# A mixture-of-experts stage with its tile loop one step deeper, routing matmuls moved, and closing norms regrouped

## The edit

- Tile loop: `turn_h` and `down_tile` each run one iteration later than before (tile j's down projection, copy and store come two iterations behind its gate and up, and `turn_h` stands in front of `gate_up_tile`). The ring of 6 fetch buffers and the order of SyncE's issues stay.
- Routing: the counts and positions of the first batch stand in front of the second shared gate-up, those of the later batches in front of the last shared down projection; on VectorE some products of the shared experts move behind the routing.
- GpSimd adds the kept shared part of groups 0, 1 and 3 to `X`, after all rows are spread and before it gathers batch 1.
- Closing norms: two units overlap on VectorE (`begin_unit`, `end_unit`), and ScalarE scales both halves of a unit.
- Takes inside the loop: they begin 9 instead of 8 tiles into the next batch, at 4 per 3 tiles instead of 5 per 4.

```diff
 ALL_E = EXPERTS + SHARED
...
 SLOT_TILES = tuple((P * TOP_E * (hi - lo) + EXPERTS * (P - 1)) // P for lo, hi in BATCHES)
-RING, STORES, GATHERS, LAG = 6, 4, 8, 8
+RING, STORES, GATHERS, LAG = 6, 4, 8, 9
 EMB = 33
...
 FREQ = 10.0
...
         arrived = [sem(f"arrived{r}") for r in range(RING)]
...
         fetched = [sem(f"fetched{r}") for r in range(GATHERS)]
-        taken = sem("taken")
+        taken, based = sem("taken"), sem("based")
         x_turned, x_ready, gated, silued, h_ready, h_turned, hT_ready, downed, y_ready = (sem(f"tile_{n}") for n in (
...
         grouped = lambda x: x.rearrange("p i (g e) -> p i g e", g=GROUPS_E)
...
                 bring_batch(0)
...
                     spread_batch(b)
+                for b, (lo, hi) in enumerate(BATCHES):
+                    pool.wait_ge(spread[b], 16 * TOP_E * (hi - lo))
+                pool.wait_ge(added, 2 * len(EARLIER))
+                pool.wait_ge(taken, pairs_until(0))
+                for g in EARLIER:
+                    for i in range(2):
+                        x = m.X[:, 4 * g + 2 * i:4 * g + 2 * i + 2, :].rearrange("p i d -> p (i d)")
+                        pool.tensor_tensor(x, x, m.XT[:, i, g * BANK:(g + 1) * BANK], ALU.add).then_inc(based, 1)
                 for b in range(1, LAST + 1):
...
 
...
 
...
                 gate_up(0, EARLIER[0], 0)
-                gate_up(1, EARLIER[0], 1)
                 t.wait_ge(narrowed, 3)
...
                 positions(EARLY)
+                gate_up(1, EARLIER[0], 1)
+                owners_of(EARLY)
                 gate_up(2, EARLIER[1], 0)
-                owners_of(EARLY)
                 gate_up(3, EARLIER[1], 1)
...
                 down(1)
+                positions(LATE)
                 down(2)
-                positions(LATE)
                 owners_of(LATE)
...
                 XB, GB, TB, DB = 0, 2, 4, 6
...
                 t.wait_ge(prod_done, SHARED * len(EARLIER))
...
                 t.wait_ge(m.experts_loaded, 16 * LOADS)
-                for j in range(-2, ALL + 1):
+                for j in range(-2, ALL + 2):
                     if j + 2 < ALL:
                         turn_x(j + 2)
+                    if 1 <= j < ALL + 1:
+                        turn_h(j - 1)
                     if 0 <= j + 1 < ALL:
                         gate_up_tile(j + 1)
-                    if 0 <= j < ALL:
-                        turn_h(j)
-                    if j == 1:
+                    if j == 2:
                         t.wait_ge(offsets_set, LAST + 1)
-                    if j >= 1:
-                        down_tile(j - 1)
+                    if j >= 2:
+                        down_tile(j - 2)
                 t.wait_ge(x_ready, ALL)
...
                 t.wait_ge(hT_ready, ALL)
...
                         a.wait_ge(left[j % STORES], nth(j - STORES, STORES))
...
 
-                for j in range(-2, ALL + 1):
+                for j in range(-2, ALL + 2):
                     if j + 2 < ALL:
...
                         silu_tile(j + 1)
-                    if j >= 1:
-                        y_copy(j - 1)
+                    if j >= 2:
+                        y_copy(j - 2)
                 for h in range(SHARED):
...
                 load_table(a, m, ACT.Sqrt)
-                for u in range(UNITS):
-                    norm_root(a, m, s, u)
-                    norm_second(a, m, s, u)
+                for u in range(UNITS + 1):
+                    if u < UNITS:
+                        norm_root(a, m, s, u)
+                    if u >= 1:
+                        norm_second(a, m, s, u - 1)
+                        x = m.X[:, 2 * u - 2, :]
+                        a.activation(x, x, ACT.Identity, bias=s.shift[:, u - 1, 0:1], scale=s.rstd[:, u - 1, 0:1]).then_inc(s.normed_first, 1)
 
...
             def _(v):
...
                     dve.wait()
...
                         multiply_shared(4)
-                        multiply_shared(5)
                     v.tensor_tensor(MASK[:, of, :], rest[:, of, 0:EXPERTS], masked[:, of, 0:EXPERTS], ALU.not_equal).then_inc(masks, 1)
...
                 def count_tiles(b):
...
                 v.wait_ge(m.ebias_loaded, 16)
...
                 route(*BATCHES[0])
-                multiply_shared(0)
                 count_tiles(0)
...
                 own_tiles(0)
+                multiply_shared(0)
+                own_offsets(0)
                 multiply_shared(1)
-                own_offsets(0)
                 route(BATCHES[1][0], TILES)
+                multiply_shared(5)
                 for b in LATE:
...
                 for b in LATE:
...
                     if b < 0:
...
                     since = pairs_until(b - 1) if b else 0
-                    return min(pairs_until(b), since + max(0, (j - FIRST[b + 1] - LAG) * 5 // 4))
+                    return min(pairs_until(b), since + max(0, (j - FIRST[b + 1] - LAG) * 4 // 3))
 
                 done = 0
-                for j in range(-1, ALL):
-                    if j >= 0:
-                        h_copy(j)
+                for j in range(-1, ALL + 1):
+                    if j >= 1:
+                        h_copy(j - 1)
                     if j + 1 < ALL:
                         multiply(j + 1)
-                    if j >= 0:
+                    if 0 <= j < ALL:
                         shares(j)
+                        if done == pairs_until(0) < due(j):
+                            v.wait_ge(based, 2 * len(EARLIER))
                         while done < due(j):
...
 
-                def finish_unit(u):
-                    x, g = m.X[:, 2 * u:2 * u + 2, :], u // 2
-                    if g in LATER:
+                def begin_unit(u):
+                    if u // 2 in LATER:
                         v.wait_ge(down_done, 2 * len(EARLIER) + u % 2 + 1)
-                        shared = m.PS[:, 4 + u % 2, :]
-                    else:
-                        shared = m.XT[:, u % 2, g * BANK:(g + 1) * BANK]
-                    v.tensor_tensor(x, shared.rearrange("p (i d) -> p i d", i=2), x, ALU.add).then_inc(s.summed, 1)
-                    v.wait_ge(s.summed, u + 1)
+                        x = m.X[:, 2 * u:2 * u + 2, :]
+                        dve.chain(v.tensor_tensor(x, m.PS[:, 4 + u % 2, :].rearrange("p (i d) -> p i d", i=2), x, ALU.add))
                     norm_sum(v, dve, m, s, u, None)
+
+                def end_unit(u):
                     norm_scale(v, dve, s, u)
-                    norm_first(v, m, s, u)
 
...
                 v.wait_ge(taken, pairs_until(LAST - 1))
-                finish_unit(0)
+                begin_unit(0)
+                begin_unit(1)
+                end_unit(0)
                 for h in range(SHARED):
                     multiply_shared(SHARED * len(EARLIER) + h)
-                    finish_unit(1 + h)
-                finish_unit(3)
+                    begin_unit(2 + h)
+                    end_unit(1 + h)
                 for n in range(pairs_until(LAST - 1), len(pairs)):
...
                         if i == BATCHES[LAST][0]:
-                            finish_unit(4)
-                            finish_unit(5)
+                            end_unit(3)
+                            begin_unit(4)
+                            begin_unit(5)
+                            end_unit(4)
+                            end_unit(5)
                         if i % 2:
                             v.wait_ge(taken, n + 1)
-                            finish_unit(i // 2)
+                            begin_unit(i // 2)
+                            end_unit(i // 2)
 
...
 def build(nc, d):
```

## The computation

```python
        masked = jnp.where(smask, sfc, 0.0)
        _, topk_idx = jax.lax.top_k(masked, TOP_K)
        tw = jnp.take_along_axis(scores, topk_idx, axis=1)
        tw = tw / (tw.sum(-1, keepdims=True) + 1e-20)
        tw = (tw * SCALE).astype(xf.dtype)
        combine = jnp.zeros((T, E), xf.dtype).at[jnp.arange(T)[:, None], topk_idx].add(tw)

        def expert_step(acc, inp):
            gu, dn, c = inp
            g = xf @ gu[:I].T
            u = xf @ gu[I:].T
            o = jax.nn.silu(g) * u @ dn.T
            return (acc + c[:, None] * o, None)
        routed, _ = jax.lax.scan(expert_step, jnp.zeros_like(xf), (experts_gate_up, experts_down, combine.T))
        sh = jax.nn.silu(xf @ shared_gate_w.T) * (xf @ shared_up_w.T)
        shared_out = sh @ shared_down_w.T
        return (routed + shared_out).reshape(b, s, h)
...
    x = _layernorm(x + _L1_ffn_ref(...), axis=-1)
```

## The kernel as it stood

| what | value |
| --- | --- |
| median of 3 runs | 1054.45 us |
| the profiled execution's own time | 1053.92 us |
| its span | 1052.1 us |
| TensorE busy | 819.9 us (78%) |
| VectorE busy | 681.6 us (65%) |
| GpSimd busy | 416.0 us (40%) |
| ScalarE busy | 406.2 us (39%) |
| first matmul of the tile loop | 684.3 us from the span's start |
| last matmul of the tile loop starts | 1003.4 us from the span's start |
| start of the last norm's scaling on ScalarE | 1048.07 us from the span's start |

### Its profile

How to read it: one execution, slowest core, us unless ns; L and a number is a source line. 1 busy time by engine, 2 the same in 40 slices (tenths; PEclk the granted TensorE clock), 3 DMA queues, 4 the chain that set the end, 5 groups by cost and what they waited for, 6 DMA issues and landing times. The chain is left out here.

```text
span 1052.1 us, 13195 instructions
## 1 busy us (share of the span) xinstructions
PE 819.9 (78%) x3469; PEld 555.1 (53%) x3469; DVE 681.6 (65%) x1586; ACT 406.2 (39%) x978; POOL 416.0 (40%) x346
## 2 busy tenths in 40 slices
PE   7795788607781877865976879899989999999960
PEld 2343333203330664633544665588868888887840
DVE  4897698999899765846796574563225232335576
ACT  5463411320130445424012343255545555555531
POOL 0630537464656400110256101577737300046663
PEclk9898988957995998979996988999999999999985
DMA  7000000000020051000997191368868655578843
GB/s 263 1 1 16 0 0 1 1 0 0 0 81 0 31 175 45 1 0 1 362 409 282 47 424 58 111 209 258 258 191 247 208 164 161 162 215 245 252 140 110
DMA packets 88960, 134.90 MB, mean 128 GB/s; under 512 B 14104, under 2 KB 72280, under 8 KB 87610
## 3 DMA queue, kind: packets, MB, share of 16 engines
q1 hardware_dynamic: 79154, 108.45, 30.2%
q0 software_dynamic: 9216, 25.18, 7.8%
q10 hardware_dynamic: 520, 0.43, 0.2%
HBM read 68.87 MB, written 65.14 MB: 127 GB/s over the span
## 5 line engine op out<-in xcount | busy, mean ns | idle before, releaser
L2121 PE MATMUL PS<-EW,ex_xgT 128*128 x756 | 196.4, 382 | 0.6 <-ACT ex_xgT L2187 0.2
L2353 DVE COPY IV<-PS 128x128 f32<-128x128 f32 x189 | 55.1, 292 | 183.9 <-PE PS L2128 179.5
L1999 POOL DMA_INDIRECT IV<-outputs,ex_row x96 | 92.8, 966 | 163.9 <-DMA outputs<-zeros 112.9
L2121 PEld LDWEIGHTS PS<-EW,ex_xgT 128*128 128x128 f32 x756 | 129.4, 191 | 12.0 <-issue 2.0
L1991 POOL DMA_INDIRECT sorted<-X,ex_row x96 | 97.6, 1017 | 87.0 <-DVE ex_row L2271 58.3
L2134 PE MATMUL PS<-EW,IV 128*128 x378 | 113.0, 381 | 0.0
L2199 ACT ACTIVATE zeros<-PS 128x256 f32<-128x256 f32 x189 | 72.6, 384 | 50.5 <-PE PS L2134 50.5
L2193 ACT ACTIVATE IV<-PS 128x128 f32<-128x128 f32 x189 | 52.5, 278 | 84.7 <-PE PS L2121 84.7
L2106 PE MATMUL PS<-ident,ex_xg 128*128 128x128 f32 x378 | 73.3, 276 | 5.6 <-DMA ex_xg<-sorted 5.4
L2187 ACT ACTIVATE ex_xgT<-PS 128x256 f32<-128x256 f32 x189 | 71.5, 378 | 12.6 <-PE PS L2106 12.3
L2106 PEld LDWEIGHTS PS<-ident,ex_xg 128*128 128x128 f32 x378 | 52.4, 142 | 28.2 <-DMA ex_xg<-sorted 10.5
(11 more groups left out here) (393 smaller groups left out, 1710.0 us busy)
## 6 DMA issues: line engine op xcount, KB each, us to landing
ex_xg<-sorted SPq DMA_DIRECT2D x189, 128.0 KB, 2.6
outputs<-zeros SPq DMA_DIRECT2D x189, 128.0 KB
sorted<-zeros SPq DMA_DIRECT2D x2, 6656.0 KB, 40.4
EW<-in_experts SPq DMA_DIRECT2D x8, 1536.0 KB, 20.9
sorted<-zeros SPq DMA_DIRECT2D x1, 11776.0 KB, 48.3
XT<-in_xT SPq DMA_DIRECT2D x4, 512.0 KB, 8.5
X<-in_x SPq DMA_DIRECT2D x4, 512.0 KB, 5.5
out<-X SPq DMA_DIRECT2D x4, 512.0 KB, 2.9
```

Of the source, the lines that this page charges most:

```text
L1999: pool.indirect_dma_start(YG[:, n % GATHERS, :], None, m.outputs[b][:, :], bass.IndirectOffsetOnAxis(ap=row[:, i, k:k + 1], axis=0)).then_ ...
L2121: ins = t.matmul(m.PS[:, GB + j % 2, 0:D], XGT[:, j % 2, k, :], weights_of(j, k * D), start=k == 0, stop=k == KD - 1)
L2353: v.tensor_copy(HGT[:, j % 2, :], m.PS[:, 4 + j % 2, 0:P]).then_inc(hT_ready, 1)
```

## Forecast, written ahead of the run

The prediction took TensorE, packed at 1.63 us a tile, to bound the loop, with late fetches making it wait. Sum: 1054.4 + 24 (loop) - 14 (head and tail) = about 1064 us, range 1045 to 1080.

## On the chip

Run time went up by 2.4%.

The changed kernel takes 1082.17 us (median of 4 runs, 1079.17 to 1086.01), the kernel before beside it 1055.49 us. The ratio is 1.0245, with a 95% interval of 1.0216 to 1.0273: slower by about 26 us. The profiled execution took 1080.22 us and its span is 1078.4 us, 26.3 us more than before.

The account below looks back on a forecast made before the run.

Parts of the forecast that it names:

- the lead of the fetches: Tile loop: each fetch is issued one 1.63 us period later, leaving 2.28 us instead of 3.91 us until its transpose.
- a deeper loop cannot shorten a packed TensorE: Tile loop: TensorE's matmuls already run back to back, one tile every 1.63 us, so more depth gains nothing there.
- the price of the late fetches: Tile loop: a tile costs about a third of the shortfall more, 11 + 19 = 30 us, net plus 24 us.
- 6 us of waits that were there before: Tile loop: about 6 us of waits for fetches already in the kernel before, taken off the 30 us.
- The way to the other side: Tile loop: fetches land at 2.1 to 2.3 us, the loop keeps 1.63 us, about 1044 us; faster by over 0.2%: 0.24.
- The head: Ahead of the tile loop: counts no longer stand behind a down projection; spreading and loop start some 3.5 us earlier.
- The tail: Closing takes and norms: gains of 5 us for the first four units, 2 us for the next three, up to 4 us for gathers.
- the slower loop: Closing takes: a slower loop leaves the gathers further ahead, a gain of up to 4 us.

## Looking back

### Why the prediction was right in its direction and wrong in its size

The forecast was 1064 us, slower by some 10 us; measured are 1082.17 us against 1055.49, and in the traces 26.3 us more.

**The main cause of the loss is the lead of the fetches.** SyncE issues the fetch of tile j+7 behind the store of tile j. With the down projection one iteration later that store, and with it the fetch, comes one period of 1.63 us later, and the fetch has 2.28 us until its transpose instead of 3.91 (2.28 is what the trace shows where nothing is late). This step of the prediction held. In the tile loop, 357.5 us long instead of 320.5, the transposes' weight loads now wait 39.9 us for fetched tiles instead of 10.5. A seventh fetch buffer, which gives the 3.9 us back and changes nothing else, took the changed kernel from 1082 to 1047.02 us, and 34 of the loop's 37 us came back; a fifth buffer instead of a sixth in the kernel before, which takes the same period away and changes nothing else, made it 1093.07 us; and putting the loop alone back, with GpSimd's adds, the takes and the moved counts left as changed, gave 1043.85 us.

**That a deeper loop cannot shorten a packed TensorE** also held: with the lead restored the deep loop is 323.4 us, the old one with the rest of the change 318.2 us, and the loop of the kernel before 320.5 us.

**The step that failed: the price of the late fetches.** The prediction took the median landing time of a stretch, took a third of what it exceeds the lead by as the loss per tile (because fetch, transpose and store close a circle over three iterations), and summed to 30 us, 24 us net of 6 us of waits that were there before. Measured are 37.1 us. The medians went down (2.4 us in batch 0, 2.7 us from 925 to 1003 us), which alone should have made the loss smaller than forecast. What the medians hide is the spread. The clearest stretch is 870 to 925 us, where no rows are spread or gathered, and where the median, 2.2 us before, lies below the lead, so that the prediction's way of pricing gives no loss: the windows view of the kernel before

```profile
870.00:925.00 55.00, 54.94 (x304) 46.05 (x303) 16.21 (x67) 31.59 (x102) 0.00 (x0) 1.00 0.53 162
```

and of the changed kernel (length, then busy us and count of TensorE's matmuls, its weight loads, VectorE, ScalarE and GpSimd, then the granted clock, the DMA share and GB/s):

```profile
870.00:925.00 55.00, 53.23 (x279) 43.83 (x280) 17.78 (x62) 29.00 (x93) 0.00 (x0) 1.00 0.47 147
```

The same 55 us hold 279 matmuls instead of 304, 8% fewer, at the same granted clock of 1.00 (the 2.4 GHz level). The median landing there is 2.1 us, below the lead of 2.28 us, but the slowest is 3.2 us. In the changed kernel's waits of this stretch:

```profile
PEld PS L2114 <- DMA ex_xg<-sorted: 3.0, 7, 0.9
PEld PS L2129 <- issue: 2.6, 8, 0.4
```

Seven of 31 tiles came late, and eight times the gate-and-up weights waited on TensorE's own queue: 5.6 us, against some 4.5 us for the 2.8 tiles that are missing (25 matmuls, 9 for each tile). A fetch that comes early gives nothing back to a packed engine, and one that comes late among others in time costs its whole excess over the lead, not a third of it: after landings of 3.17 and 3.87 us, which are 0.89 and 1.59 us over it, the transposes came 0.93 and 1.61 us late. So the loss goes by the upper tail of the landing times. A third is near the truth only where most fetches are late, as in batch 2: there 20 of the 25 fetches whose landing is known took over 2.28 us, the excess averaged over all 25 is 0.70 us, and the batch lost 0.27 us for each tile. In batch 1 only 13 of 45 did, the excess averaged over all 45 is 0.20 us, and the batch lost 0.20 us for each tile.

The forecast put 0.1 us on about 110 tiles and 0.4 us on the last 48, by batches some 5, 6 and 19 us, less the 6 us; lost were 5.2, 18.4 and 13.4 us. Batch 1, of whose 91 tiles it can have priced about 60 at 0.1 us, carries 12 of the 13 us by which the loop was forecast too short; what batch 2 lost less than its 19 us is about the 6 us that were taken off. The way to the other side that the forecast named, fetches that land near their minimum, had its premise nearly met, with medians of 2.1 to 2.7 us, and still the loop lost 37 us.

Where this core moved fewer bytes, fetches landed sooner: before, 2.2 us in the median at 162 GB/s (870 to 925 us) and 3.5 us at 242 GB/s (around 925 to 1000 us, where GpSimd also gathers rows; no run separates the two). The Trainium skill, page DMA: Bandwidth & Descriptors, section Latency and other measured facts, says that a lighter load on HBM makes the fixed cost of a DMA smaller; this trace agrees, with those two medians.

**The head was put at 3.5 us and gave 0.7 us.** The counts of the later batches did start 3.7 us earlier (674.20 instead of 677.89), and the spreading of batch 1 at 679.46 instead of 683.22. But the loop's first transpose came only at 683.56 instead of 684.26, because the down projection that was moved behind the counts took 5.41 us there. Ahead of it TensorE had done 2.0 us of small matmuls in 3.15 us, and the granted clock of its own stretch (677.42 to 682.83) was 0.68, a mixture of the two levels (1.2 and 2.4 GHz); the same down projection took 3.7 us ahead of the counts at a granted clock of 1.00, and 3.7 / 0.68 is 5.4. So moving it cost 1.7 of the 2.8 us that are missing; that work still stood ahead of the loop was left out of the forecast. Also, the shared experts began 1.0 us later in this execution (642.14 instead of 641.17), ahead of anything that was changed; that this is the rest is not shown, for with a seventh buffer they began at 642.90 and the loop at 682.83. A seventh buffer or the old loop left the head much as it is, with first transposes at 682.83 and 683.16 us.

**The tail was put at 11 us and gave 10.1 us**: the takes left behind the loop end 4.9 instead of 8.1 us after the last copy (3.2 us, forecast up to 4), the first four units take 8.2 instead of 12.6 us (4.4, forecast 5), and the next three with their takes 9.3 instead of 11.9 (2.6, forecast 2). The last takes and the last unit came out 0.1 us longer; the takes wait there for the rows that GpSimd gathers (1.7 us before and after). With the old loop put back the part from the last copy to the end is still 38.0 us, so nearly all of this gain belongs to the regrouped norms, the adds moved to GpSimd and the takes. For the takes the forecast's reason, the slower loop, held at most in part, and its size was in that measure luck: with the old, fast loop they end 6.2 us after the last copy, so 1.9 of the 3.2 us do not need a slower loop.

Summed: -0.7 + 37.1 - 10.1 = 26.3 us. Of the 16.8 us between this and the forecast's +9.5, the loop has 13.1, the head 2.8, and the tail 0.9. (The forecast's own terms are +24, -3.5 and -11; it rounds them to 10.)

### What to carry to other kernels

When a store moves later in a pipeline, look at what the DMA queue issues behind it: the lead of a fetch is set by the order of the issues and the ring, and a ring sized for the old depth is one buffer short for the new one. Deepen the ring with the loop, or leave the loop alone where its busiest engine has no gaps. Where an engine is packed, price a short lead by the slow part of the landing times and not by their median, and a fetch that is late among others in time at its whole excess.

### What the runs showed of the hardware

- A fetch of 128 KB, issued behind a store of the same size, never landed in under 2.0 us and landed in 2.1 to 2.7 us in the median of the stretches shown of the changed kernel (of 95 fetches whose landing its trace tells); single ones took 3.2 to 3.9 us even with the loop 12% slower.
- Idle time of TensorE's queue has no fixed name: moving four register loads ahead of a wait took 17.0 us of "issue" time ahead of weight loads away (17.2 to 0.2) and added 17.3 us of waits of weight loads for fetches (39.9 to 57.2), with the profiled loop only 2.3 us shorter and the median time 6 us.
- Six adds of 128x512 on GpSimd took 7.4 us at 836 us, in a part of the loop where it was idle before; no loss can be seen from them (loop 318.2 us with them and the old order, 320.5 us without).
